# Two chained linear layers folded into one matrix: the first two of sixteen steps taken from unsplit f32 operands, with reordered splits, divisions and bank copies

## What was changed

Steps 0 and 1 are no longer split: `whole` multiplies `quan` by the staged dense weight, both plain f32, and `whole_u` does the same for the adapters, from a copy of them that ScalarE reorders (`a1_whole`). The splits of `quan` for these steps go, and the splits of the dense weight's tiles 0 to 3, first used in the second quarter, move behind those of tiles 4 to 7. Tiles 4 and 5 are loaded ahead of the adapters. GpSimd instead of ScalarE divides steps 5 and 6. ScalarE copies the four banks of the first quarter ahead of the masks of step 6, with the rounding of step 4 between the copies. The low-rank products are issued at other places: between the products of a step's parts in steps 2 and 3, and between the two halves of steps 4 and 5. VectorE has the same operations with the sums of steps 3 to 6 at other places. The diff, without its shortest hunks:

```diff
--- before.py
+++ after.py
@@ -62,7 +62,7 @@
...
         b22_raw = sb(raws, "b22_raw", [P, KT, HB], f32)
-        sb(raws, "below_ut", [P, DT, NB * R1], f32)
+        a1_whole = sb(raws, "a1_whole", [P, DT, NB * R1], f32)
         ut = sb(raws, "ut", [P, D], f32)
@@ -188,6 +188,8 @@
...
         weff_used = sem("weff_used")
+        whole_mm = sem("whole_mm")
+        a1_turned = sem("a1_turned")
@@ -256,8 +258,10 @@
...
         SLOT = {"b0": 0, "a0": 1, "a1": 2, "w": 3}
-        SPLITS = [B0[0], A0[0], B0[1], B0[2], W[0], W[1], A0[1], A1, W[2], W[3], W[4], W[5], W[6], W[7]]
-        BY_POOL = [B0[1], B0[2], W[0], W[1], A0[1], W[2], W[3], A1, W[4], W[5], W[6], W[7]]
+        WHOLE = 2
+        SPLITS = [B0[0], A0[0], B0[1], B0[2], A0[1], W[4], W[5], W[6], A1, W[7], W[0], W[1], W[2], W[3]]
+        BY_POOL = [B0[1], B0[2], A0[1], W[4], W[5], W[6], A1, W[7], W[0], W[1], W[2], W[3]]
         BY_VECTOR = [B0[0], A0[0]]
@@ -313,7 +317,7 @@
...
-        NORM_BY_A = (4, 5, 6, 9, 13, 15)
+        NORM_BY_A = (4, 9, 13, 15)
@@ -366,10 +370,10 @@
...
         def weff_hi_wait(eng, k, t=OP - 1):
-            eng.wait_ge(weff_hi_ready, OP * k + t + 1)
+            eng.wait_ge(weff_hi_ready, OP * (k - WHOLE) + t + 1)
         def weff_lo_wait(eng, k):
-            eng.wait_ge(weff_lo_ready, OP * (k + 1))
+            eng.wait_ge(weff_lo_ready, OP * (k - WHOLE + 1))
@@ -425,10 +429,12 @@
...
             load_w(3)
+            load_w(4)
+            load_w(5)
             sp.wait_ge(ids_in, 16)
...
                 load_a1(b)
-            for t in range(4, DT):
+            for t in range(6, DT):
                 load_w(t)
@@ -550,7 +556,7 @@
...
             def low_weff(k):
-                if k >= 3:
+                if k >= 3 + WHOLE:
                     weff_used_wait(pool, k - 3)
@@ -589,29 +595,29 @@
...
             add_eye(0)
-            low(W[0])
-            low(W[1])
             weigh(2)
...
             diag(3)
-            low_weff(0)
             low(A0[1])
-            normalise(3)
             diag(4)
             diag(5)
-            low(W[2])
-            low(W[3])
-            low_weff(1)
-            low(A1)
+            low(W[4])
+            normalise(3)
+            low(W[5])
             diag(6)
             diag(7)
-            low(W[4])
-            low(W[5])
+            low(W[6])
+            low(A1)
+            low(W[7])
+            low(W[0])
             low_weff(2)
-            low(W[6])
-            low(W[7])
+            normalise(5)
+            low(W[1])
+            low(W[2])
             low_weff(3)
+            normalise(6)
+            low(W[3])
             add_eye(5)
@@ -684,7 +690,7 @@
...
-                if k >= 3 and t == 0:
+                if k >= 3 + WHOLE and t == 0:
                     weff_used_wait(act, k - 3)
@@ -694,6 +700,9 @@
...
                 act.wait_ge(m_acc, 4 * q + bank + 1)
+                if q == 0:
+                    low_wait(act, A1)
                 half = ((b11_raw, b12_raw) if q < 2 else (b21_raw, b22_raw))[bank % 2]
@@ -733,48 +742,52 @@
...
             copy_delta(1)
-            masks(0, range(1, 4))
+            masks(0, range(1, NM))
+            copy_delta(2)
+            high(A0[1])
+            masks(1, range(NM))
+            copy_delta(3)
+            masks(2, range(0, 2))
+            high(W[4])
+            high(W[5])
+            stage_wait(act, A1)
+            a.activation(a1_whole[:].rearrange("p t (b r) -> p t b r", b=NB), staged(A1), ACT.Copy).then_inc(a1_turned, 1)
+            masks(2, range(2, NM))
+            copy_delta(4)
+            high(W[6])
+            high(A1)
+            masks(3, range(0, 3))
+            high(W[7])
+            masks(3, range(3, NM))
+            copy_delta(5)
             high(W[0])
-            masks(0, range(4, NM))
-            copy_delta(2)
-            masks(1, range(0, 2))
+            high_weff(2, 0)
             high(W[1])
-            masks(1, range(2, 4))
-            high_weff(0, 0)
-            high_weff(0, 1)
-            masks(1, range(4, NM))
-            copy_delta(3)
-            for piece in (A0[1], A1, W[2]):
-                high(piece)
-            masks(2, range(NM))
-            high_weff(1, 0)
-            copy_delta(4)
-            high(W[3])
-            high_weff(1, 1)
-            copy_delta(5)
-            high(W[4])
-            masks(3, range(0, 3))
-            high(W[5])
-            masks(3, range(3, NM))
-            copy_delta(6)
+            high_weff(2, 1)
             normalise(4)
             masks(4, range(0, 2))
-            high_weff(2, 0)
-            high_weff(2, 1)
+            high(W[2])
+            copy_delta(6)
             masks(4, range(2, NM))
-            for piece in (W[6], W[7]):
-                high(piece)
+            high_weff(3, 0)
+            high(W[3])
+            high_weff(3, 1)
+            masks(5, range(NM))
             copy_delta(7)
-            normalise(5)
-            high_weff(3, 0)
-            masks(5, range(0, 1))
-            high_weff(3, 1)
-            masks(5, range(1, NM))
+            take_m(0, 0)
+            take_m(0, 1)
+            high_weff(4, 0)
+            take_m(0, 2)
+            take_m(0, 3)
+            masks(6, range(0, 2))
+            high_weff(4, 1)
             copy_delta(8)
-            normalise(6)
-            masks(6, range(0, 2))
-            for m in range(6, STEPS):
+            masks(6, range(2, 5))
+            take_ut(0)
+            masks(6, range(5, NM))
+            for m in range(7, STEPS):
@@ -783,9 +796,9 @@
...
                         take_m(ended, bank)
-                if m >= 7 and m + 2 < STEPS:
+                if m + 2 < STEPS:
                     copy_delta(m + 2)
-                if m > 6 and m in NORM_BY_A:
+                if m in NORM_BY_A:
                     normalise(m)
@@ -1041,9 +1054,13 @@
...
                         dve.wait_ge(folded, FOLDED.index(k) + 1)
-                    if k >= 3:
+                    if k >= 3 + WHOLE:
                         weff_hi_wait(dve, k - 3)
                         weff_lo_wait(dve, k - 3)
+                    elif k >= 3:
+                        dve.wait_ge(whole_mm, k - 3 + 1)
+                        weff_used_wait(dve, k - 3)
                     if k in DIAGONAL:
@@ -1063,13 +1080,32 @@
...
                 dequantise(0, n)
-            for n in range(2, 7):
+            for n in range(2, 5):
                 count(1, n)
-                if n == 5:
+            for k in (1, 2, 3):
+                if k == 1:
+                    count(k, 5)
                     weigh(3)
-            WEIGH_AT = {2: 3, 3: 0, 4: 0}
-            for i in range(2, STEPS + 1):
+                else:
+                    weigh(k + 2)
+                    count(k, 5)
+                count(k, 6)
+                count(k + 1, 0)
+                minus_norm(k)
+                count(k + 1, 1)
+                plus_norm(k)
+                dequantise(k, 0)
+                dequantise(k, 1)
+                count(k + 1, 2)
+                dequantise(k, 2)
+                count(k + 1, 3)
+                dequantise(k, 3)
+                count(k + 1, 4)
+            weigh(6)
+            for n in range(5, 7):
+                count(4, n)
+            for i in range(5, STEPS + 1):
@@ -1089,8 +1125,6 @@
...
                     for n in range(4):
-                        if WEIGH_AT.get(i) == n:
-                            weigh(i + 2)
                         count(i, n + 2)
@@ -1349,14 +1383,12 @@
...
                 first, last_step = j == 0, j == NJ - 1
-                if k == 0:
-                    low_wait(pe, A1)
                 if first and q:
...
                     hi, lo = weff_hi[:, k % 3, t, :], weff_lo[:, k % 3, t, :]
-                    t_.matmul(ps_u[:, 0:QC], a1_hi[:, o, :], hi, start=first and t == 0, stop=False)
+                    t_.matmul(ps_u[:, 0:QC], a1_hi[:, o, :], hi, start=first and t == 0 and q > 0, stop=False)
                     t_.matmul(ps_u[:, 0:QC], a1_lo[:, o, :], hi, start=False, stop=False)
@@ -1392,6 +1424,12 @@
...
                     weff_hi_wait(pe, k, t)
+                    if k < NJ + WHOLE:
+                        high_wait(pe, W[k % NJ * OP + t])
+                        low_wait(pe, W[k % NJ * OP + t])
+                    if t and k in (4, 5):
+                        delta_product(2 * k)
                     for i, h in banks:
@@ -1403,24 +1441,43 @@
...
-            def accumulate_by_parts(k):
-                banks = [(i, h) for i in range(QI) for h in range(2)]
+            def high_by_high(k):
                 for t in range(OP):
...
                     high_wait(pe, W[k * OP + t])
-                    for i, h in banks:
+                    for i, h in [(i, h) for i in range(QI) for h in range(2)]:
                         t_.matmul(acc[2 * i + h][:], weff_hi[:, k % 3, t, i * P:(i + 1) * P],
```

(60 more changed lines are left out.)

## The program it belongs to

```python
# layer 0: weight quantised to a codebook, plus a low-rank delta
lora_delta = lora_B @ lora_A * (32.0 / 64)
cb = codebook / jnp.clip(jnp.max(jnp.abs(codebook)), 1e-08)      # 8 values
scale = jnp.exp(scale_log)
normalized = (weight + lora_delta).reshape(O, I // 128, 128) / scale
thresholds = (cb[:-1] + cb[1:]) * 0.5
idx = jnp.searchsorted(thresholds, normalized, side='left')
w = (cb[idx] - normalized) + normalized
w_eff = (w * scale).reshape(O, I) + lora_delta
x = x + x @ w_eff.T                                              # x: (8, 256, 1024) f32
# layer 1: dense weight plus the adapter that each batch names
A, Bm = lora_A[adapter_indices], lora_B[adapter_indices]         # rank 16
x = x + (x @ W + (x @ A) @ Bm)
```

## Baseline

| | us |
|---|---|
| median of 3 runs | 315.54 (315.39 to 315.94) |
| the profiled execution's own time | 315.28 |
| its span in the trace | 313.5 |
| TensorE busy | 292.9 (93%) |
| VectorE busy | 251.2 (80%) |
| ScalarE busy | 176.4 (56%) |
| GpSimd busy | 114.5 (37%) |

### Profiler output for the unedited kernel

How to read it: one execution, slowest core, us unless ns; L and a number is a source line. 1 busy time by engine, 2 the same in 40 slices (tenths; PEclk the granted TensorE clock), 3 DMA queues, 4 the chain that set the end, 5 groups by cost and what they waited for, 6 DMA issues and landing times.

```text
span 313.5 us, 4603 instructions
## 1 busy us (share of the span) xinstructions
PE 292.9 (93%) x1412; PEld 246.4 (79%) x1412; DVE 251.2 (80%) x419; ACT 176.4 (56%) x297; POOL 114.5 (37%) x105
## 2 busy tenths in 40 slices
PE   1395989999999999999999999999999999999996
PEld 1283878788788878888888888888888888888885
DVE  6899999999999999999996946928838649559341
ACT  3898999999999698586143413413505323234100
POOL 0899989899899957332000000000000000000000
PEclk9999899999999999999999999999999999999999
DMA  6964210110114000053037091380450640821202
GB/s 189 371 224 158 69 35 9 62 33 33 35 36 168 0 2 0 0 166 104 0 85 254 1 311 24 86 249 0 140 195 0 206 129 0 293 42 53 83 33 101
DMA packets 13475, 31.17 MB, mean 99 GB/s; under 512 B 2322, under 2 KB 7954, under 8 KB 12434
## 3 DMA queue, kind: packets, MB, share of 16 engines
q1 hardware_dynamic: 13458, 30.98, 31.1%
HBM read 22.58 MB, written 8.39 MB: 99 GB/s over the span
## 4 chain that ended last, share of the span: by engine, by line
PE 79%; DVE 10%; ACT 6%; issue 4%; DMA 1%; SPq 0%; DVEq 0%; ACTq 0%
PE acc L1374 13%; PE acc L1495 11%; PE acc L1494 11%; PE acc L1493 11%; PE acc L1382 6%; DVE q_ps L1022 6%; PE q_ps L1493 5%; PE q_ps L1494 5%; PE q_ps L1495 5%; PE ps_u L1480 5%; ACT mask L682 3%; PE acc L1499 2%; ACT b_raw L698 1%; PE ps_d L1341 1%; DVE q_ps L1017 1%
## 5 line engine op out<-in xcount | busy, mean ns | idle before, releaser
L1022 DVE SCALAR_TENSOR_TENSOR q_ps<-mask,dcb,q_ps 128x512 f32<-128x512 uint8 x96 | 71.6, 745 | 3.7 <-ACT mask L682 1.9
L682 ACT ACTIVATE mask<-norm,negbrk 128x512 uint8<-128x512 f32 x96 | 62.5, 719 | 1.3 <-DVE norm L995 1.1
L1374 PE MATMUL acc<-w_hi,weff_hi 128*128 128x512 f32 x96 | 37.6, 392 | 0.4 <-ACT b_raw L698 0.4
L1374 PE MATMUL acc<-w_lo,weff_hi 128*128 128x512 f32 x96 | 37.5, 391 | 0.0
L1382 PE MATMUL acc<-w_hi,weff_lo 128*128 128x512 f32 x128 | 32.1, 392 | 0.6 <-POOL weff_lo L557 0.6
L857 ACT ACTIVATE p_hl<-ps_u 128x256 fp32r<-128x256 f32 x8 | 3.1, 382 | 44.2 <-PE ps_u L1480 44.2
L1382 PEld LDWEIGHTS acc<-w_hi,weff_lo 128*128 128x128 f32 x128 | 23.2, 188 | 5.3 <-POOL weff_lo L557 1.1
L823 ACT ACTIVATE s_hi<-s_whole 128x1024 fp32r<-128x1024 f32 x8 | 8.5, 1063 | 32.5 <-DVE s_whole L1139 32.5
L557 POOL TENSOR_TENSOR weff_lo<-quan,weff_hi 128x256 fp32r<-128x256 f32 x32 | 24.1, 769 | 7.2 <-ACT weff_hi L691 7.1
L1341 PE MATMUL ps_d<-a_hi,b_hl 128*128 128x256 f32 x32 | 10.4, 343 | 15.7 <-DVE a_lo L929 6.0
L1493 PE MATMUL acc<-t_hi,s_hi 128*128 128x512 f32 x64 | 24.9, 389 | 0.0
(11 more groups left out here) (181 smaller groups left out, 818.5 us busy)
## 6 DMA issues: line engine op xcount, KB each, us to landing
x_raw<-xT SPq DMA_DIRECT2D x8, 1024.0 KB, 5.8
y_out<-y SPq DMA_DIRECT2D x14, 512.0 KB, 2.9
stage<-w SPq DMA_DIRECT2D x8, 512.0 KB, 5.7
b_raw<-lora_b SPq DMA_DIRECT2D x64, 64.0 KB, 3.5
wraw<-weight SPq DMA_DIRECT2D x14, 256.0 KB, 3.0
y_out<-y SPq DMA_DIRECT2D x3, 256.0 KB, 2.0
stage<-weight SPq DMA_DIRECT2D x2, 256.0 KB, 5.9
stage<-lora_a SPq DMA_DIRECT2D x8, 64.0 KB, 2.7
```

Source lines behind the costliest of these rows:

```text
L682: a.activation(mask[:, k % 2, i, :], norm[:, k % NN, :], ACT.Sign, bias=negbrk[:, i + 1:i + 2]).then_inc(mask_ready, 1)
L1022: v.scalar_tensor_tensor(out=bank, in0=mask[:, k % 2, n - 1, :], scalar=dcb[:, n:n + 1], in1=bank, op0=ALU.mult, op1=ALU.add).then_inc(sel ...
L1374: t_.matmul(acc[2 * i + h][:], weff_hi[:, k % 3, t, i * P:(i + 1) * P], w[:, j * OP + t, h * HB:(h + 1) * HB], start=j == 0 and n == 0 and ...
```

## Forecast, written ahead of the run

VectorE was taken to set the pace up to step 4, then TensorE, with ScalarE's rounding deciding when step 4 starts; 315.54 - 1.5 = 314.0 us, range 312.4 to 316.0.

## Measured

Run time stayed within half a per cent, up by 0.24%.

| | before | after |
|---|---|---|
| median | 315.53 us (20 runs) | 316.35 us (20 runs) |
| ratio after to before | | 1.0024, 95% interval 1.0017 to 1.0031 |
| the profiled execution, its span | 315.28, 313.5 us | 316.40, 314.6 us |

The change makes the kernel 0.8 us slower. The forecast was 1.5 us faster.

A forecast was written before the change was run, and what follows sets the result against it.

The forecast's parts named there:

- Steps 0 and 1 from f32 operands: First quarter: 8 plain f32 products replace 24 split ones, so step 2 can start about 3 us sooner, at 38 us.
- a price of 0.5 to 1.0 us per product: Assumed time of one plain f32 product in steps 0 and 1; sixteen at 1.0 us and two low-rank updates: some 18 us.
- ScalarE delivers the rounding of step 4 at about 54 us: It stood at 54.66 us; step 4 was to start at 54.2 instead of 55.69 us, 1.5 us gained.
- The low-rank products only move between steps: On TensorE, the low-rank products were taken only to move between steps; no gain or loss was counted for this.
- From step 4 on TensorE is the limit: From step 4, at 55.69 us before the change, TensorE was said to hardly stop until the end.
- the layer change has 2.2 us of slack: Low part of T2 ends at 146.3 us, its product starts at 148.51 us, so the 1.5 us gain survives.
- GpSimd's work comes out even: GpSimd loses four subtractions and gains two divisions, taken as about even.
- ScalarE's stricter order could cost 1.5 us: VectorE waits for masks of steps 4 to 6, GpSimd's late low parts come later: 317.0 us; slower had chance 0.18.

## Review

### Why the prediction was wrong

The change makes the kernel slower, 316.35 against 315.53 us, because ScalarE and TensorE hold each other up in steps 4 and 5, in a ring of waits that the new places of two low-rank products close (product n makes the low-rank delta of step n, which ScalarE copies out of PSUM). TensorE issues product 8 only behind its wait for the rounding of step 4's second half, and product 9 behind the whole of step 4. ScalarE, whose instructions run in the order written, waits 0.82 us and 2.44 us for them, and what stands behind in its order comes late: the copy of the adapters' sums (TensorE waits 1.02 us), the rounding of step 5 (TensorE 0.38 us, GpSimd 3.21 us), and, as GpSimd then works without a gap up to 114 us, a late low part at step 12 (TensorE 0.47 us). That is the path that ended last: GpSimd's share of it went from nothing to 17% of the span. With only these two products issued earlier the same kernel took 314.76 us, against 315.60 us of the kernel before on the same chip: the 0.8 us loss became a 0.8 us gain, and TensorE's waits of 1.02, 0.38 and 0.47 us were gone. With only the copy of the adapters' sums moved ahead of the copy of delta 8 it took 315.02 us. So it is the ring as a whole that is shown as the cause; opening it at either place gives back more than the 0.8 us lost.

Point by point:

- *Steps 0 and 1 from f32 operands leave TensorE ready for step 2 about 3 us sooner, at a price of 0.5 to 1.0 us per product.* The price is right, near its upper end: the eight f32 products that stand for the 24 split ones of a step took 7.13 us, 0.9 us each. The gain was larger: step 2 began at 36.45 instead of 41.17 us, where 38 us was forecast. The Trainium skill, FP8 and Floating Point Precision, TensorE Precision Notes, says that true FP32 makes four passes through the array; this trace agrees, 0.89 us against 0.23 us from one split product to the next (55.98 and 56.21 us, for example).
- *ScalarE delivers the rounding of step 4 at about 54 us, so step 4 starts at 54.2, 1.5 us gained.* It was rounded at 52.44 us and step 4 started at 52.95 us, 2.74 us sooner. It was VectorE that decided there, not ScalarE, which waited 1.34 us for the weights, which VectorE finished 0.3 us later than in the kernel before. And of the 2.74 us, 0.94 us were not a lead: products 8 and 9, 0.47 us each, had been done by then in the kernel before and were still to come. The net lead was 1.8 us.
- *The low-rank products only move between steps.* This is the step that failed. It counted their time, which does not change, and not what waits for their results. Each one is followed by a copy at a fixed place in ScalarE's order, and everything behind that copy moves with the product. Between the start of step 4 and the adapters' product of step 5 TensorE went from 2.74 us ahead to 0.62 us behind; of these 3.36 us the two deferred products themselves are 0.94 us, and the other 2.4 us lie at the three waits of 0.37, 1.02 and 0.38 us.
- *From step 4 on TensorE is the limit, and 1.5 us survives to the end, since the layer change has 2.2 us of slack.* A lead as large as 1.5 us was never brought to the layer change, so its slack was not tested; the largest that came to step 15, 0.48 us (adapters' product at 131.79 against 132.27 us, with both edits), did reach the end whole (profiled executions of 314.80 and 315.28 us). What had been overlooked is that VectorE, to which the change gives nothing, stays close behind. With the two products earlier ScalarE waited until 66.83 us for VectorE's weights of step 6 (66.13 us in the kernel before), then worked without a wait up to the copy that low-rank product 13 needs at the end of the second quarter. TensorE's wait there was 1.36 us against 0.58 us before, and the product started at 82.75 against 82.91 us (in an execution of 315.12 us, where the median is 314.76). That is also why both edits together, the products and the copy of the adapters' sums earlier, gave 314.79 us, no more than the products alone. Even without the ring, then, the kernel gained 0.8 us and not 1.5 us.
- *GpSimd's work comes out even, and ScalarE's stricter order could cost 1.5 us.* The first half is right: 113.6 against 114.5 us busy, and with the two divisions back on ScalarE the kernel took 317.58 us. The second half named the right engine as the way to the slower side, and GpSimd's low parts did come late (TensorE's 0.47 us at 114.2 us). But it put the loss on late masks for VectorE, and VectorE idled 1.4 us for masks between 10 and 140 us, less than the 1.9 us before; it was TensorE and GpSimd that waited.

### What to carry to other kernels

Moving an instruction is not free, though its own time does not change, when another engine consumes its result at a fixed place in its own order: list what stands behind that consumer, and check that the producer does not stand behind a wait for one of those. A product that fills a gap belongs ahead of the engine's next wait, not behind it, so the consumer is served while the engine waits. And follow a lead through every later hand-over (here the copies of four banks at a quarter's end) before adding it to the end of the kernel, and ask whether the engine that feeds those hand-overs (here VectorE) got any faster.

### What the runs showed of the hardware

An f32 product of 128 by 128 by 512 is recorded as two matmul records of about 0.59 us (32 records for the 16 products of steps 0 and 1), and the products follow each other at about 0.9 us. TensorE's granted clock averaged 0.89 from 30 to 45 us in the kernel before, where 3.24 us of waiting stood just ahead of the products of step 1. It stood at 0.50, the lower of its two levels (1.2 of 2.4 GHz), from 31.3 to 33.0 us, the first of these two rows. In the changed kernel, where TensorE had no wait longer than 0.9 us from 20 to 52 us, it was 1.00 (second row):

```profile
31.30:33.00 1.70, 1.70 (x6) 1.31 (x6) 1.70 (x3) 1.67 (x3) 1.70 (x1) 0.50 0.47 154
```

```profile
30.00:45.00 15.00, 13.61 (x55) 8.96 (x54) 14.72 (x28) 14.88 (x27) 15.00 (x9) 1.00 0.11 37
```

A row gives its stretch (from, to, length), the busy time of TensorE, its weight loads, VectorE, ScalarE and GpSimd, and then the clock, the share of the DMA engines and GB/s. The lower clock had made part of step 1 slower before: its first eight products took 3.38 us where eight of step 2 took 2.11 us. That gain was not in the forecast, and it too lies in a stretch whose lead was given back by step 5.
